# A second weight product in split precision for the last steps, extra matmuls at the start and a shorter last normalisation

**Trace summary.** The page is one execution under the profiler, slowest core; times in us unless marked ns, Lnnn a source line. Parts: engine busy times, 40 slices in busy tenths (PEclk is TensorE's granted clock), DMA queues, the critical chain, the costliest instruction groups (busy, mean ns, idle before and its releaser), DMA issues.

```text
span 135.9 us, 2324 instructions
## 1 busy us (share of the span) xinstructions
PE 122.8 (90%) x678; PEld 108.0 (79%) x678; DVE 106.5 (78%) x203; ACT 103.8 (76%) x208; POOL 94.7 (70%) x140
## 2 busy tenths in 40 slices
PE   0689969999999999999999999999999999999900
PEld 0377859889998899889988988899888888989800
DVE  0084999999988997989999689949748977685761
ACT  3040676986987997979897796998879979959770
POOL 2059799779899998965799498851686338356662
PEclk9999999999999999999999999999999999999996
DMA  3799999994951080008044804000400030404444
GB/s 99 193 377 357 360 276 357 335 292 179 204 194 69 0 154 5 0 0 154 5 77 81 153 2 154 0 5 6 148 0 0 25 134 0 154 0 154 150 147 171
DMA packets 13324, 17.58 MB, mean 129 GB/s; under 512 B 768, under 2 KB 10624, under 8 KB 13312
## 3 DMA queue, kind: packets, MB, share of 16 engines
q1 hardware_dynamic: 12016, 13.63, 29.3%
q0 software_dynamic: 1008, 3.67, 14.2%
q10 hardware_dynamic: 288, 0.13, 0.7%
HBM read 9.57 MB, written 4.19 MB: 101 GB/s over the span
## 4 chain that ended last, share of the span: by engine, by line
PE 79%; DMA 5%; DVE 5%; POOL 5%; issue 2%; SPq 1%; POOLq 0%; DVEq 0%
PE y_bank L813 20%; PE v_bank L824 19%; PE attn_bank L748 15%; PE k_bank L777 8%; DMA x_tok<-x 5%; PE k_bank L800 4%; PE y_bank L766 4%; PE k_bank L787 3%; PE k_bank L795 2%; PE gate_bank L730 2%; DVE hidden L569 2%; PE y_bank L763 1%; POOL gx L279 1%; POOL gx L285 1%; POOL norm_tile L335 1%
## 5 line engine op out<-in xcount | busy, mean ns | idle before, releaser
L813 PE MATMUL y_bank<-wr,mixed_r 128*128 128x256 f32 x128 | 30.1, 379 | 0.0
L824 PE MATMUL v_bank<-wv,k_act 128*128 128x256 f32 x120 | 28.4, 379 | 0.0
L813 PEld LDWEIGHTS y_bank<-wr,mixed_r 128*128 128x128 f32 x128 | 23.6, 190 | 3.1
L319 POOL TENSOR_TENSOR o_tok<-o_tok,y_tok 128x512 f32<-128x512 f32 x14 | 18.5, 1321 | 9.7 <-DVE o_tok L631 9.5
L824 PEld LDWEIGHTS v_bank<-wv,k_act 128*128 128x128 f32 x120 | 22.0, 190 | 2.5
L285 POOL TENSOR_TENSOR gx<-x_chan,gate_wide 128x512 f32<-128x512 f32 x14 | 18.6, 1362 | 1.7 <-ACT gate_wide L384 1.7
L435 ACT ACTIVATE shifted<-y_bank,one_minus_mu 128x512 f32<-128x512 f32 x24 | 15.1, 685 | 4.1 <-PE y_bank L766 4.1
L292 POOL TENSOR_TENSOR hidden_lo<-hidden,hidden_hi 128x512 fp32r<-128x512 f32 x12 | 15.8, 1331 | 3.4 <-ACT hidden_hi L400 3.4
L304 POOL TENSOR_TENSOR norm<-norm,minus_half 128x4 f32<-128x4 f32 (+1 forms) x18 | 16.8, 936 | 1.5
L569 DVE TENSOR_TENSOR_SCAN hidden<-gate_bank,hidden,gx 128x512 f32<-128x512 f32 x12 | 15.2, 1275 | 0.7 <-issue 0.5
L478 ACT ACTIVATE o_tok<-o_tok,norm 128x256 f32<-128x256 f32 x28 | 15.3, 609 | 0.0
(11 more groups left out here) (98 smaller groups left out, 275.0 us busy)
## 6 DMA issues: line engine op xcount, KB each, us to landing
x_tok<-x SPq DMA_DIRECT2D x8, 512.0 KB, 8.9
x_chan<-xT SPq DMA_DIRECT2D x7, 512.0 KB, 9.5
x_tok<-bias_tiles POOLq DMA_DIRECT2D x7, 512.0 KB, 4.8
out<-o_tok SPq DMA_DIRECT2D x7, 512.0 KB, 3.0
x_chan<-xT SPq DMA_DIRECT2D x2, 256.0 KB, 4.7
wout<-WoutT SPq DMA_DIRECT2D x1, 256.0 KB, 6.2
wk<-WkT SPq DMA_DIRECT2D x1, 256.0 KB, 8.4
wr<-WrT SPq DMA_DIRECT2D x1, 256.0 KB, 8.7
```

Of the source, the lines that this page charges most:

```text
L319: gp.tensor_tensor(pair(o_tok[s % ROW_BUFS], p), pair(o_tok[s % ROW_BUFS], p), pair(y_tok[s % ROW_BUFS], p), ALU.add).then_inc(s_res2, 1)
L813: last = t.matmul(y_bank[p][:, (k % 2) * C:(k % 2 + 1) * C], mixed_r[s % 2][:, h, k * P:(k + 1) * P], wr[:, h, :], start=(h == 0), stop=(h ...
L824: last = t.matmul(v_bank[:, (k % 2) * C:(k % 2 + 1) * C], k_act[s % 2][:, h, k * P:(k + 1) * P], wv[:, h, :], start=(h == 0), stop=(h == H ...
```

**Starting point.**

| what | value |
|---|---|
| time before, median of 3 | 138.23 us (138.12 to 138.75) |
| the profiled execution's own time, and its span | 137.84 us, 135.9 us |
| TensorE busy, matmuls | 122.8 us (90% of the span) |
| VectorE busy | 106.5 us (78%) |
| ScalarE busy | 103.8 us (76%) |
| GpSimd busy | 94.7 us (70%) |
| TensorE busy from 24 to 125 us of the span | all of it |
| TensorE share of the chain that ended last | 79% |
| v product in the page: 120 matmul records of line 824 | 28.4 us |
| a VectorE product or sum of 128 x 512, mean (line 631) | 686 ns |
| a GpSimd subtraction of 128 x 512, mean (line 292) | 1,331 ns |
| a ScalarE square of 128 x 512, mean (line 463) | 636 ns |

**Computes.**

```python
g = sigmoid(einsum('bld,d->bl', x, Wg[0]) + bg[0])
h = (1.0 - g_t) * h + g_t * x_t              # a scan over the 2048 tokens
attn = einsum('bld,ed->ble', H, Wout) + bout
y = layernorm(x + attn)
y_prev = y shifted by one token
yr = mu_r * y + (1.0 - mu_r) * y_prev
yk = mu_k * y + (1.0 - mu_k) * y_prev
r = sigmoid(einsum('btc,dc->btd', yr, W_r))
k = einsum('btc,dc->btd', yk, W_k)
k_act = square(relu(k))
out = layernorm(y + r * einsum('btc,dc->btd', k_act, W_v))
```

**Change tried.** For steps 4, 5 and 6 (counted from 0), the v product is made of three products of rounded operands. ScalarE writes the square rounded into `k_hi`; VectorE squares `relu_k` in place (`k_full`); GpSimd writes the difference into `k_lo` (`k_low`). The weight `wv` is split once in the same way, on ScalarE and GpSimd. The next step's relu waits for `k_low`, since it overwrites `relu_k`. Five more `keep_warm()` calls stand at the head of TensorE's list, GpSimd does `gated(0, 1)` ahead of `bias_first(0)`, the small columns of the last two tiles take two GpSimd operations in place of four, with both last normalisations on VectorE, and the lists of all four engines are in a new order.

```diff
+V_SPLIT = (4, 5, 6)
...
+            def k_low(s, h):
+                pool.wait_ge(s_k_full, upto(V_SPLIT.index(s), h + 1))
+                pool.wait_ge(s_v, upto(s - 2))
+                gp.tensor_tensor(k_lo[s % 2][:, h, :], relu_k[:, h, :], k_hi[s % 2][:, h, :].bitcast(F32), ALU.subtract).then_inc(s_k_low, 1)
...
             def small2_tile(k):
-                n, m = norm_tile[k - 2], moments[k - 2]
-                signal = s_small_tile[k - 2]
+                n = norm_tile[k - 2]
                 pool.wait_ge(s_stats_tile[k - 2], 2)
-                gp.tensor_scalar(n[:, 1:2], m[:, 1:2], 1.0, EPS, ALU.mult, ALU.add).then_inc(signal, 1)
-                gp.tensor_scalar(n[:, 0:1], m[:, 0:1], -1.0, 0.0, ALU.mult, ALU.add).then_inc(signal, 1)
-                pool.wait_ge(signal, 2)
-                gp.tensor_tensor(n[:, 2:3], n[:, 1:2], minus_half[:, 0:1], ALU.pow).then_inc(signal, 1)
-                pool.wait_ge(signal, 3)
-                gp.tensor_tensor(n[:, 3:4], n[:, 0:1], n[:, 2:3], ALU.mult).then_inc(s_ln_tile[k - 2], 1)
+                gp.tensor_scalar(n[:, 0:1], moments[k - 2][:, 1:2], 1.0, EPS, ALU.mult, ALU.add).then_inc(s_small_tile[k - 2], 1)
+                pool.wait_ge(s_small_tile[k - 2], 1)
+                gp.tensor_tensor(n[:, 1:2], n[:, 0:1], minus_half[:, 0:1], ALU.pow).then_inc(s_ln_tile[k - 2], 1)
...
-            bias_rows(); bias_first(0); gated(0, 1); bias_first(1); add_bias(1); small1(0, 0); gated(1, 0)
+            bias_rows(); gated(0, 1); bias_first(0); bias_first(1); add_bias(1); small1(0, 0); gated(1, 0)
...
+            gated(7, 1); small1(5); res2(3, 0); hid_low(6, 1); res2(3, 1); small2(2); k_low(4, 0); k_low(4, 1)
+            hid_low(7, 0); small1(6); res2(4, 0); hid_low(7, 1); small2(3); small1(7, 0); res2(4, 1)
+            k_low(5, 0); k_low(5, 1); small2(4); small1(7, 1); k_low(6, 0); res2(5, 0); k_low(6, 1); res2(5, 1)
...
                 if s >= 1:
                     act.wait_ge(s_square, upto(s - 1))
+                if s - 1 in V_SPLIT:
+                    act.wait_ge(s_k_low, upto(V_SPLIT.index(s - 1)))
...
-                sc.activation(k_act[s % 2][part], relu_k[part], ACT.Square).then_inc(s_square, 1)
+                dest = k_hi if s in V_SPLIT else k_act
+                sc.activation(dest[s % 2][part], relu_k[part], ACT.Square).then_inc(s_square, 1)
...
+            def k_full(s, h):
+
+                dve.wait_ge(s_square, upto(s, h + 1))
+                v.tensor_tensor(relu_k[:, h, :], relu_k[:, h, :], relu_k[:, h, :], ALU.mult).then_inc(s_k_full, 1)
...
-                v.tensor_scalar(o, o, n[:, 2:3], n[:, 3:4], ALU.mult, ALU.add).then_inc(s_last_norm2[k], 1)
+                o = o_tok[s % ROW_BUFS][:, k, :]
+                v.tensor_scalar(o, o, moments[k - 2][:, 0:1], norm_tile[k - 2][:, 1:2], ALU.subtract, ALU.mult).then_inc(s_last_norm2[k], 1)
...
-                for k in (2 * p, 2 * p + 1):
-                    for h in range(HALVES):
-                        last = t.matmul(v_bank[:, (k % 2) * C:(k % 2 + 1) * C], k_act[s % 2][:, h, k * P:(k + 1) * P], wv[:, h, :],
-                                        start=(h == 0), stop=(h == HALVES - 1))
+                if s in V_SPLIT:
+                    pe.wait_ge(s_low[2], 1)
+                    pe.wait_ge(s_k_low, upto(V_SPLIT.index(s)))
+                    parts = ((k_hi, wv_lo), (k_hi, wv_hi), (k_lo, wv_hi))
+                else:
+                    parts = ((k_act, wv),)
+                for k in (2 * p, 2 * p + 1):
+                    for n, (part, w) in enumerate(parts):
+                        for h in range(HALVES):
+                            last = t.matmul(v_bank[:, (k % 2) * C:(k % 2 + 1) * C], part[s % 2][:, h, k * P:(k + 1) * P], w[:, h, :],
+                                            start=(n == 0 and h == 0), stop=(n == len(parts) - 1 and h == HALVES - 1))
...
-            logits(0, 0); logits(0, 1); keep_warm(); keep_warm(); attn(0, 0); logits(1); wg_rows(); attn(0, 1)
+            keep_warm(); keep_warm(); keep_warm(); keep_warm(); keep_warm(); logits(0, 0); logits(0, 1)
+            keep_warm(); keep_warm(); attn(0, 0); logits(1); wg_rows(); attn(0, 1); keep_warm(); keep_warm()
...
-            attn(6, 0); k_prod(4, 0); r_prod(4, 1); k_prod(4, 1); transpose_y(5, 0); v_prod(3, 1)
-            transpose_y(5, 1); attn(6, 1); v_prod(4, 0); attn(7, 0); r_prod(5, 0); r_prod(5, 1); k_start(5)
...
+            attn(5, 1); v_prod(3, 0); r_prod(4, 0); k_start(4); v_prod(3, 1); k_prod(4, 0); transpose_y(5, 0)
+            attn(6, 0); k_prod(4, 1); r_prod(4, 1); attn(6, 1); transpose_y(5, 1); v_prod(4, 0); attn(7, 0)
...
+            k_prod(6, 1); v_prod(5, 0); r_prod(6, 1); v_prod(5, 1); transpose_y(7, 1); k_prod(7, 0)
+            v_prod(6, 0); r_prod(7, 0); v_prod(6, 1); k_prod(7, 1); v_prod(7, 0); r_prod(7, 1); v_tile(2)
+            v_tile(3)
```

More of the change, by code:

```diff
@@ L61, in build @@
         wk_lo = sb("wk_lo", [P, HALVES, C], F32R)
+        wv_hi = sb("wv_hi", [P, HALVES, C], F32R)
+        wv_lo = sb("wv_lo", [P, HALVES, C], F32R)
         bias = sb("bias", [P, 1, C])
@@ L84, in build @@
         moments = [sb(f"moments{k}", [P, 2]) for k in range(2)]
-        norm_tile = [sb(f"norm_tile{k}", [P, 4]) for k in range(2)]
+        norm_tile = [sb(f"norm_tile{k}", [P, 2]) for k in range(2)]
         stats = [[sb(f"stats{n}_{b}", [P, 2, 6]) for b in range(2)] for n in range(2)]
@@ L94, in build @@
         k_act = [sb(f"k_act{b}", [P, HALVES, GROUP]) for b in range(2)]
+        k_hi = [sb(f"k_hi{b}", [P, HALVES, GROUP], F32R) for b in range(2)]
+        k_lo = [sb(f"k_lo{b}", [P, HALVES, GROUP], F32R) for b in range(2)]
         r_gate = [sb(f"r_gate{b}", [P, TILES, C]) for b in range(2)]
@@ L125, in build @@
         s_bias_first = sem("s_bias_first")
-        s_high = [sem(f"s_high{n}") for n in range(2)]
-        s_low = [sem(f"s_low{n}") for n in range(2)]
+        s_high = [sem(f"s_high{n}") for n in range(3)]
+        s_low = [sem(f"s_low{n}") for n in range(3)]
         s_wg = sem("s_wg")
@@ L155, in build @@
         s_square = sem("s_square")
+        s_k_full = sem("s_k_full")
+        s_k_low = sem("s_k_low")
         s_r = sem("s_r")
@@ L250, in weight_low @@
             def weight_low(n):
-                w, w_hi, w_lo = ((wout, wout_hi, wout_lo), (wk, wk_hi, wk_lo))[n]
+                w, w_hi, w_lo = ((wout, wout_hi, wout_lo), (wk, wk_hi, wk_lo), (wv, wv_hi, wv_lo))[n]
                 pool.wait_ge(s_high[n], 1)
@@ L344, in _ @@
             pool.wait_ge(s_const, 2)
-            bias_rows(); bias_first(0); gated(0, 1); bias_first(1); add_bias(1); small1(0, 0); gated(1, 0)
+            bias_rows(); gated(0, 1); bias_first(0); bias_first(1); add_bias(1); small1(0, 0); gated(1, 0)
             gated(1, 1); small1(0, 1); weight_low(0); add_bias(2); gated(2, 0); gated(2, 1); hid_low(2, 0)
[L347 to L353, removed]
+            hid_low(2, 1); small1(1); gated(3, 0); gated(3, 1); add_bias(3); add_bias(4); weight_low(1)
+            hid_low(3, 0); hid_low(3, 1); res2(0, 0); small1(2); add_bias(5); gated(4, 0); res2(0, 1)
+            gated(4, 1); hid_low(4, 0); small2(0); hid_low(4, 1); small1(3); res2(1, 0); gated(5, 0)
+            add_bias(6); gated(5, 1); weight_low(2); hid_low(5, 0); res2(1, 1); hid_low(5, 1); small1(4)
+            gated(6, 0); gated(6, 1); add_bias(7); res2(2, 0); hid_low(6, 0); small2(1); res2(2, 1); gated(7, 0)
+            gated(7, 1); small1(5); res2(3, 0); hid_low(6, 1); res2(3, 1); small2(2); k_low(4, 0); k_low(4, 1)
+            hid_low(7, 0); small1(6); res2(4, 0); hid_low(7, 1); small2(3); small1(7, 0); res2(4, 1)
+            k_low(5, 0); k_low(5, 1); small2(4); small1(7, 1); k_low(6, 0); res2(5, 0); k_low(6, 1); res2(5, 1)
             res2(6, 0); small2(5); res2(6, 1); small2(6); small2(7, 0); small2_tile(2); small2_tile(3)
@@ L360, in weight_high @@
             def weight_high(n):
-                w, w_hi, loaded = ((wout, wout_hi, s_wout), (wk, wk_hi, s_wk))[n]
+                w, w_hi, loaded = ((wout, wout_hi, s_wout), (wk, wk_hi, s_wk), (wv, wv_hi, s_wv))[n]
                 act.wait_ge(loaded, 16)
@@ L480, in norm2 @@
                     return
[L481 to L487, removed]
+                act.wait_ge(s_ln[1], upto(s, 1))
+                sc.activation(o[:, n, :], o[:, n, :], ACT.Identity, scale=m[:, 2, n:n + 1], bias=m[:, 3, n:n + 1]).then_inc(s_last_norm2[n], 1)
             sc.preload_act_table(ACT.Sigmoid)
@@ L496, in _ @@
             gate_cols(3); shift(0, 1); hid_high(2, 0); relu(0, 0); hid_high(2, 1); square(0, 0); weight_high(1)
[L497 to L515, removed]
@@ L516, in _ @@
-            norm2(7, 1); norm2(7, 2)
+            gate_all(3); decay(3); sig_r(0, 0); weight_high(2); norm1(1, 0); norm1(1, 1); gate_cols(4)
+            relu(0, 1); hid_high(3, 0); square(0, 1); carry(2); shift(1, 0); sig_r(0, 1); hid_high(3, 1)
```

(82 more changed lines are left out.)

**Effect.** The edit cost 1.5% of the run time.

| | before | after |
|---|---|---|
| time, median | 138.23 us | 140.15 us |
| ratio after / before, 95% interval | | 1.0151 (1.0114 to 1.0188) |
| span of the profiled execution | 135.9 us | 138.0 us |
| VectorE busy | 106.5 us | 113.9 us |
| GpSimd busy | 94.7 us | 103.1 us |

The change made the kernel 1.5% slower. Most of the chain that ended last has moved off TensorE.

The account below looks back on a forecast made before the run. The prediction took TensorE to bound the kernel where the change acts. Its terms, 1.7 + 1.0 + 0.6 - 0.8 = 2.5 us saved, gave 135.7 us, range 134.0 to 137.9 us.

Parts of the forecast that it names:

- the new order: Reordered engine lists: claimed to bring the k product forward a little; no separate cost was given.
- split calls: Six v calls in steps 4 to 6: 1.44 us each instead of 1.73 us, saving 1.7 us.
- front: Start of the kernel: second gate half about 1.1 us earlier, GpSimd's first-scan part earlier; 1.0 us counted.
- tail: Last tile's path: two small GpSimd operations with their gaps leave it, saving about 0.6 us.
- TensorE bounds these steps: Steps 4 to 6: TensorE busy without a gap, so shorter calls shorten the time unless new waits arise.
- The square costs about 0.7 us: Six new VectorE squares in the split steps: about 0.7 us each, with idle time available for them.
- new waits: Between last square and first v call: 2 us of work against about 0.5 us slack; 0.8 us in all.
- The way to the other side: TensorE stalls about 2 us in each split step, front gives nothing: 141.9 us at worst; slower given 0.09.

**Why the prediction was wrong.**

The main cause of the slowdown is that the new VectorE square reads both operands from SBUF, and such an operation stands still until the GpSimd operation that is running has ended. Its mean was 1,298 ns in place of 685, up to 1.77 us. With one of the two operands taken from PSUM, the work as it was and one more wait for TensorE, the squares took 683 ns and the kernel 137.16 us in place of 140.15 us; it was then faster than the kernel before (0.9907, 0.9874 to 0.9941). The hold cost about 3.0 us, more than all the gains of the change. By the runs, the hold (3.0 us) and the new order (0.75 us), less the split calls (1.8 us) and front and tail (0.27 us), add up to 1.7 us more; measured were 1.9 us.

Point by point:

- *TensorE bounds these steps, and six split calls save 1.7 us.* The saving was right: split calls held the chain for 1.43 us each, and taking the split out of the kernel whose square reads PSUM (137.16 us) leads to 138.97 us, 1.8 us more. But in the changed kernel TensorE waited in these steps, and no longer bounded them throughout.
- *The square costs about 0.7 us and its new waits 0.8 us in all.* This is the step that failed: a square took 1.30 us in the mean, and the hold alone cost 3.0 us. The 0.7 us came from a VectorE product that had one operand in PSUM. The forecast looked at how much idle time the two engines had, and not at whether they can run at the same time. From the two traces, new waits and restarts of TensorE were about 1 us ahead of the v call of step 4 and 2 us ahead of the k product of step 7: against the kernel with the PSUM operand, TensorE's r calls stand 0.9 us later after the first (96.53 against 95.62 us) and 3.0 us later after the second (122.25 against 119.23 us). VectorE's list is in fixed order, so the last square of step 6, and the normalisation just ahead of it, which was held too (1.35 us; 0.99 us with the PSUM operand in the squares), also delayed `mixed_low(7, 0)`, the low part of step 7's k operand, which has nothing to do with them, and it was that operation TensorE waited for.
- *The new order costs nothing.* It wasn't priced. With the v product plain in the changed kernel's order the time was 138.97 us, 0.5% above the kernel before (1.0023 to 1.0070), although front and tail are in it. Against the kernel before with front and tail alone (138.22 us) the new order costs 0.75 us, together with the split of the weight, which stood in it unused and wasn't taken out by itself. The trace names 0.4 us of it as two waits of TensorE. TensorE is 0.9 us later at the last r call (126.67 against 125.81 us); that part lies in the stretches in which its order was changed, and which single move makes it wasn't tested.
- *The front gives 1.0 us.* It gave nothing: the second gate half was computed 0.75 us earlier, but the warm-up calls ran until 5.6 us, past the arrival of the first half's input at 4.4 us, so the first half ended 0.2 us later than before, and the first projection waits for the scan of the first half. Shortening a path that isn't the longest one brings nothing.
- *The tail gives 0.6 us.* The operations were worth 0.65 us, of which the store behind them gave back 0.3 us. Front and tail together gave 0.27 us (0.9980, 0.9954 to 1.0006), which is not clear of nothing.
- *The way to the other side was named: stalls of 2 us in each split step, since the lists stand in fixed order.* The place was right, and 139.5 us was given for half to two thirds of such stalls; it got too small a chance, as it was built on the plain lengths of the operations and not on the hold.

That the hold depends on GpSimd's operation and not on the square is shown by the run with the square cut to 32 columns, both operands in SBUF: 193 to 1,272 ns each, ending just behind GpSimd's operation. The page "SBUF — State Buffer" of the Trainium skill, section "Who interferes with whom", states the rule: a Vector instruction with two SBUF inputs contends with a GpSimd instruction that reads SBUF, and one with at most one SBUF input, outside the modes that use two ports, doesn't. The traces agree on both sides, with 1,298 ns against 683 ns; no run here varies which memory GpSimd reads.

The trace of before could have told it (timeline: start, length):

```profile
7.16 1.60 DVE L540 TENSOR_TENSOR gx<-x_chan,gate_wide 128x256 f32<-128x256 f32 x2 [3.09 <-ACT gate_wide L382]
7.33 1.16 POOL L257 COPY bias_tiles<-bias 128x1024 f32<-128x1024 f32 x1 [5.80 <-DMA bias<-bout]
...
106.52 1.29 POOL L319 TENSOR_TENSOR o_tok<-o_tok,y_tok 128x512 f32<-128x512 f32 x1 [2.04 <-DVE o_tok L631]
106.97 0.99 DVE L593 TENSOR_SCALAR y_tok<-y_tok,norm 128x256 f32<-128x256 f32 x1
```

The first row holds two VectorE products of the same size with both operands in SBUF: one took 425 ns, and the other, which ran beside GpSimd's copy, 1,256 ns. The first scan stands behind them, so the hold is in the front of both kernels as well (1,174 ns after); what it costs there wasn't tested. The normalisation of 128 x 256 on VectorE that was held in the changed kernel took 406 ns once and 991 ns once, the long one starting at 106.97 us inside a GpSimd operation of 106.52 to 107.81 us and ending at 107.96 us. And every VectorE product or sum of 128 x 512 in steps 1 to 6 of the kernel before had an operand in PSUM.

**What to carry to other kernels.**

Price a new operation by a row that has its operands in the same memories, and beside the same neighbours: a VectorE operation with two SBUF operands takes up to its own length plus what is left of GpSimd's operation when it starts (for the squares 0.13 us less). Where the product allows it, leave one operand in PSUM; here that one operand turned 1.5% slower into 0.9% faster. Look also for VectorE operations that stand in the list behind the held one, as they are delayed with it. And look at the spread of an operation's durations, not only at its mean: a long one that ends just behind another engine's operation shows a hold that no list of waits names.

**What the runs showed of the hardware.**

A hold is not booked as idle time: the trace shows VectorE busy for 1.77 us with a 0.68 us square, so VectorE's busy time rose by 7.4 us, of which the squares' own work is 4.1 us. Also held was an operation with a single SBUF tensor of full width as input, beside two columns of factors, the normalisation of 128 x 256 (0.41 us alone, 1.35 us beside GpSimd). VectorE's statistics of 128 x 512, which read one SBUF tensor, were not: they took 696 ns in the mean. The hold goes the other way too: a GpSimd operation of two columns that started 0.01 us behind the square of 113.44 us took 0.72 us in place of 0.20 us and ended at 114.17 us, 0.05 us behind the square; and in the tail of the kernel before one of a single column took 0.47 us in place of 0.19 us, beside a VectorE sum of two SBUF operands that had started 0.01 us ahead of it. After a wait TensorE lost more than the wait: the k product of step 7 held the chain for 1.67 us after its wait of 1.4 us, and for 1.42 us where it followed without one.
